# Layer 1's first half ahead of layer 2's crossed half, GpSimd's user weights ahead of the masked product, head parameters in the set-up

**Profiler page.** The page is one execution under the profiler, slowest core; times in us unless marked ns, Lnnn a source line. Parts: engine busy times, 40 slices in busy tenths (PEclk is TensorE's granted clock), DMA queues, the critical chain, the costliest instruction groups (busy, mean ns, idle before and its releaser), DMA issues.

```text
span 340.0 us, 24187 instructions
## 1 busy us (share of the span) xinstructions
PE 325.0 (96%) x10280; PEld 219.0 (64%) x10280; DVE 308.9 (91%) x1475; ACT 257.2 (76%) x523; POOL 178.8 (53%) x204
## 2 busy tenths in 40 slices
PE   4889998999999999999999999999999999999994
PEld 3546575667676677666767667676667666676552
DVE  5779797999999999999999999999999999999781
ACT  1358687888888888888888888888888888888511
POOL 0505365456655566555665666655566555564420
PEclk9999999999999999999999999999999999999995
DMA  6652445455555545665556555555455654455000
GB/s 198 226 142 90 162 144 195 149 159 184 194 198 175 165 168 185 197 191 150 165 186 199 175 153 172 188 195 186 150 170 178 196 187 168 159 176 190 3 4 1
DMA packets 20672, 55.02 MB, mean 162 GB/s; under 512 B 10516, under 2 KB 12180, under 8 KB 20636
## 3 DMA queue, kind: packets, MB, share of 16 engines
q1 hardware_dynamic: 19784, 54.16, 48.4%
q10 hardware_dynamic: 852, 0.47, 0.6%
HBM read 54.01 MB, written 0.60 MB: 161 GB/s over the span
## 4 chain that ended last, share of the span: by engine, by line
PE 91%; DVE 3%; ACT 2%; DMA 1%; issue 1%; SPq 0%; DVEq 0%; ACTq 0%
PE x L729 25%; PE x L754 20%; PE x L781 13%; PE sc L796 12%; PE x L722 7%; PE sc L790 6%; PE x L772 3%; DVE M L452 1%; PE x L822 1%; DMA w<-in_params 1%; ACT G L380 1%; PE sc L694 1%; PE x L698 1%; DVE H L592 1%; DMA cb<-C3a 0%
## 5 line engine op out<-in xcount | busy, mean ns | idle before, releaser
L673 POOL TENSOR_TENSOR Hm<-H,M 128x800 f32<-128x800 f32 x64 | 110.7, 1730 | 132.1 <-issue 103.1
L605 DVE CUSTOM_DVE_ANT_0 junk<-sc,X 128x200 f32<-128x200 f32 x512 | 151.6, 362 | 11.2 <-PE sc L796 4.5
L380 ACT ACTIVATE G<-x 128x800 f32<-128x800 f32 x128 | 107.2, 837 | 31.0 <-PE x L729 26.6
L729 PE MATMUL x<-X,W 64*32 64x200 f32 x4000 | 120.0, 334 | 0.6 <-issue 0.4
L754 PE MATMUL x<-X,W 64*32 64x200 f32 x2048 | 98.2, 348 | 0.9 <-DVE H L592 0.6
L354 ACT ACTIVATE W<-Wc,big 128x192 f32<-128x192 f32 x256 | 94.9, 445 | 5.4 <-POOL Wc L640 5.4
L729 PEld LDWEIGHTS x<-X,W 64*32 64x32 f32 x4000 | 91.3, 137 | 2.3 <-issue 1.5
L754 PEld LDWEIGHTS x<-X,W 64*32 64x32 f32 x2048 | 55.7, 142 | 42.8 <-issue 39.8
L592 DVE SCALAR_TENSOR_TENSOR H<-x,ratio,G 128x400 f32<-128x400 f32 x128 | 75.2, 629 | 6.2 <-ACT G L390 5.4
L390 ACT ACTIVATE G<-x 128x400 f32<-128x400 f32 x128 | 57.5, 502 | 25.9 <-PE x L781 25.9
L452 DVE TENSOR_SCALAR M<-iota,lens_at 128x200 bf16<-128x200 bf16 x256 | 71.3, 340 | 0.0
(11 more groups left out here) (106 smaller groups left out, 92.2 us busy)
## 6 DMA issues: line engine op xcount, KB each, us to landing
X<-in_tokens_t SPq DMA_DIRECT2D x64, 800.0 KB, 4.4
cb<-bias_parts SPq DMA_DIRECT2D x122, 3.0 KB
cb<-bias_parts SPq DMA_DIRECT2D x122, 1.5 KB
bias_parts<-C3a SPq DMA_DIRECT2D x2, 192.0 KB, 2.5
big<-in_cbig ACTq DMA_DIRECT2D x1, 333.5 KB, 3.1
tT<-in_targets SPq DMA_DIRECT2D x1, 256.0 KB, 3.7
UT<-in_heads SPq DMA_DIRECT2D x16, 8.0 KB, 2.7
bias_parts<-C3b SPq DMA_DIRECT2D x1, 192.0 KB, 2.8
```

Source lines behind the costliest of these rows:

```text
L380: nc.scalar.activation(G1[:, s % TURN, a].rearrange("p (n m) -> p n m", n=2), x1[:, :, 0:W2C], ACT.Silu).then_inc(silu1_done, 1)
L605: last = nc.vector.tensor_tensor_reduce(out=junk[:, u], in0=sc[:, 2 * c + a, b * L:b * L + L], in1=X[:, t % TURN, u * L:u * L + L], scale= ...
L673: nc.gpsimd.tensor_tensor(Hm[:, t % TURN], H2[:, t % 2], M2[:, t % TURN], ALU.mult).then_inc(hm_done, 1)
L729: last = mm(x1[at:at + 32, r, c * L:c * L + L], weights(t, r, u, m, m + 1), X[64 * r:64 * r + 64, t % TURN, u * L:u * L + L], start=False, ...
```

**Timings so far.**

- time, median of 3 runs: 342.96 us (341.27 to 343.28)
- profiled execution, its own time: 341.8 us
- its span: 340.0 us
- granted TensorE clock, mean: 0.986
- TensorE busy, whole span: 325.0 us (96%)
- VectorE busy: 308.9 us (91%)
- ScalarE busy: 257.2 us (76%)
- GpSimd busy: 178.8 us (53%)
- from 200 to 300 us: TensorE, VectorE, ScalarE, GpSimd busy: 100.0, 96.8, 84.3, 59.8 us

**Reference program.**

```python
def dice(x, alpha):
    p = sigmoid(x)
    return p * x + (1.0 - p) * alpha * x

def din_attention(target, seq, length, p):
    t = broadcast_to(target[:, None, :], seq.shape)
    inp = concatenate([t, seq, t - seq, t * seq], axis=-1)          # 64
    h = dice(inp @ p['aW1'] + p['ab1'], p['aal1'])                  # 16
    h = dice(h @ p['aW2'] + p['ab2'], p['aal2'])                    # 8
    score = (h @ p['aW3'] + p['ab3'])[..., 0]
    score = where(arange(L)[None, :] < length[:, None], score, 0.0)
    return einsum('bl,bld->bd', score, seq)

pool1 = din_attention(target1_emb, seq1_emb, seq1_len, p)
pool2 = din_attention(target2_emb, seq2_emb, seq2_len, p)
emb = concatenate([user_emb, pool1, target1_emb, pool2, target2_emb], axis=1)
h = dice(emb @ p['mW1'] + p['mb1'], p['mal1'])
h = dice(h @ p['mW2'] + p['mb2'], p['mal2'])
y = sigmoid(h @ p['mW3'] + p['mb3'])
```

**Change tried.** Three things are changed. In TensorE's slot the first half of layer 1 is put ahead of the crossed half of layer 2. GpSimd makes the user weights of tile t + 5 ahead of the masked product of tile t, once the first half of `G2` of tile t is there. The parameters of the head, until now made in seven pieces in steps 24 to 30 of VectorE's loop, are made in one piece ahead of the loop, and their load moves from slot 13 to the set-up; the other late loads move up by one slot, and the masks of the first two tiles stay where they are.

```diff
--- before.py
+++ after.py
@@ -45,7 +45,7 @@
 RS = 6
 T_HEAD = [0, NT // 2 - 2, NT // 2]
 
-S_LATE = list(range(13, 38))
+S_LATE = list(range(13, 37))
 HCOLS = [NU * t for t in T_HEAD]
 
 
@@ -291,6 +291,7 @@
             sp.wait_ge(k8_in, 16)
             for t in range(3):
                 load_x(t)
+            late_parameters(0)
 
             sp.wait_ge(zeroed, 2)
             sp.wait_ge(c3a_ready, 1)
@@ -322,10 +323,10 @@
                     load_biases(s + 4)
                 if s in S_LATE:
                     n = S_LATE.index(s)
-                    if n < 9:
-                        late_parameters(n)
+                    if n < 8:
+                        late_parameters(n + 1)
                     else:
-                        load_users(n - 9)
+                        load_users(n - 8)
             sp.wait_ge(y_ready, 2)
             store_rows(sp, 0)
             sp.wait_ge(y_stored, 16 * 2)
@@ -533,31 +534,19 @@
             chain(nc.vector.reduce_sum(lens_at[:].rearrange("p b t r -> p (b t r)"),
                                        lens_sel[:].rearrange("p b n g -> p (b n) g"), AX_X))
 
+            def head_parameters():
+                of = slice(A_M1, A_M2 + 1)
+                dve.wait_ge(w32_in, 16)
+                nc.vector.tensor_copy(al[:, A_M1:A_M1 + 1], w32[:, MH2 + 1:MH2 + 2])
+                chain(nc.vector.tensor_copy(al[:, A_M2:A_M2 + 1], w16[:, R_MAL2:R_MAL2 + 1]))
+                gate_scales(A_M1, A_M2 + 1)
+                nc.vector.tensor_scalar(W2m[:], w32[:, 0:MH2], beta[:, A_M1:A_M1 + 1], None, ALU.mult)
+                nc.vector.tensor_tensor(w3m[:], w16[:, R_MW3:R_MW3 + 1], beta[:, A_M2:A_M2 + 1], ALU.mult)
+                nc.vector.tensor_scalar(mb3h[:], b1r[:, AH1 + 1:AH1 + 2], 0.5, None, ALU.mult).then_inc(head_scaled, 1)
+
             for t in range(2):
                 mask(t)
-
-            def head_parameters(n):
-
-                of = slice(A_M1, A_M2 + 1)
-                if n == 0:
-                    dve.wait_ge(w32_in, 16)
-                    nc.vector.tensor_copy(al[:, A_M1:A_M1 + 1], w32[:, MH2 + 1:MH2 + 2])
-                    chain(nc.vector.tensor_copy(al[:, A_M2:A_M2 + 1], w16[:, R_MAL2:R_MAL2 + 1]))
-                elif n == 1:
-                    nc.vector.tensor_scalar(is_one[:, of], al[:, of], 1.0, 2.0 ** -30, ALU.is_equal, ALU.mult)
-                    chain(nc.vector.tensor_scalar(beta[:, of], al[:, of], -1.0, 1.0, ALU.mult, ALU.add))
-                elif n == 2:
-                    chain(nc.vector.tensor_tensor(beta[:, of], beta[:, of], is_one[:, of], ALU.add))
-                elif n == 3:
-                    chain(nc.vector.reciprocal(inv_beta[:, of], beta[:, of]))
-                elif n == 4:
-                    chain(nc.vector.tensor_tensor(ratio[:, of], al[:, of], inv_beta[:, of], ALU.mult))
-                elif n == 5:
-                    nc.vector.tensor_scalar(W2m[:], w32[:, 0:MH2], beta[:, A_M1:A_M1 + 1], None, ALU.mult)
-                elif n == 6:
-                    nc.vector.tensor_tensor(w3m[:], w16[:, R_MW3:R_MW3 + 1], beta[:, A_M2:A_M2 + 1], ALU.mult)
-                    nc.vector.tensor_scalar(mb3h[:], b1r[:, AH1 + 1:AH1 + 2], 0.5, None,
-                                            ALU.mult).then_inc(head_scaled, 1)
+            head_parameters()
 
             def gate1_of_head(n):
                 cols = slice(HCOLS[n], HCOLS[n + 1])
@@ -615,8 +604,6 @@
                 if 2 <= s and s + 3 < NT:
 
                     mask(s + 3)
-                if 24 <= s < 31:
-                    head_parameters(s - 24)
             gate1_of_head(0)
             gate1_of_head(1)
             gate2_of_head(0)
@@ -666,14 +653,16 @@
             for t in range(TURN):
                 user_weights(t)
             for t in range(NT):
+                if t + TURN < NT:
+
+                    pool.wait_ge(silu2_done, 2 * t + 1)
+                    user_weights(t + TURN)
                 pool.wait_ge(mask_ready, t + 1)
                 pool.wait_ge(h2_done, 2 * t + 2)
                 if t >= TURN:
                     pool.wait_ge(sc_done, t + 1 - TURN)
                 nc.gpsimd.tensor_tensor(Hm[:, t % TURN], H2[:, t % 2], M2[:, t % TURN],
                                         ALU.mult).then_inc(hm_done, 1)
-                if t + TURN < NT:
-                    user_weights(t + TURN)
                 if 32 <= t < 39:
                     head_weights(t - 32)
 
@@ -876,10 +865,6 @@
                     pe.wait_ge(cb_in[s % TURN], biases)
 
             def slot(s, turn=None):
-                if 1 <= s <= NT:
-                    t = s - 1
-                    gated = [count(2 * t - 1, turn, 2 * TURN), count(2 * t, turn, 2 * TURN)] if t else None
-                    layer2_crossed(t, gated, turn)
                 if s < NT:
                     evacuated = count(2 * s, turn, 2 * TURN)
                     loads(s, turn)
@@ -888,6 +873,10 @@
                     if s >= 1:
                         pe.wait_ge(silu1_done, evacuated)
                     layer1(s, 0)
+                if 1 <= s <= NT:
+                    t = s - 1
+                    gated = [count(2 * t - 1, turn, 2 * TURN), count(2 * t, turn, 2 * TURN)] if t else None
+                    layer2_crossed(t, gated, turn)
                 if 1 <= s <= NT:
                     t = s - 1
                     crossed, activated = count(t + 1, turn, TURN), count(2 * t + 2, turn, 2 * TURN)
```

**After the run.** Run time went up by 3.5%.

The changed kernel took 354.4 us (352.9 to 355.43, four runs) against 342.5 us: a ratio of 1.0347, 95% interval 1.0296 to 1.0399. It is slower by 3.5%. Of the kernel with TensorE's order alone, further down, one run of four was slow (360.74 us), and the median of the other three is 354.45 us. The profiled execution's span is 353.0 us against 340.0, at the same mean granted clock of 0.986.

What follows compares the result with a forecast made beforehand. The prediction took TensorE as the chain at 4.67 us per tile, VectorE with next to no slack; a 4.48 us period gives 0.18 x 60 = 10.8 us, cut to 10 us by close engines: 333.0 us, range 328.5 to 340.0.

Steps and rivals of the forecast that it cites:

- the sum: TensorE's slot: crossed half 0.25 to 0.30 us less, 0.10 us back at once, net 0.15 to 0.20 per tile.
- The forecast's way to the slower side: Crossed half keeps 0.70 us, using half the array anywhere; wait for x1 adds 0.06 per tile: 346.5 us; slower 0.06.
- the crossed half becomes cheap behind layer 1: Layer 2 on TensorE: H is ready long before the crossed half, which costs 0.40 to 0.45 us instead of 0.70.
- what the start of the slot gives back: Behind TensorE's score: the first product waits for x1 to be read; uncovered signal and weight load cost 0.10 us.
- the mask: VectorE: user weights move from under the mask to under the gate, whose duration holds; 4.67 - 0.31 = 4.36 us.
- The head's parameters in the set-up: VectorE: about 1.5 us of small work added in set-up, as much taken from the middle: about zero.

**Why the prediction was wrong.**

**The main cause.** The change puts the crossed half of layer 2 directly ahead of a wait that TensorE makes for those same products. The array runs empty there on every tile: 0.18 us with no product, and then eight bias products that take 0.36 us instead of 0.17, together 0.37 us per tile. In a slot this and 0.22 us at its start outweigh the 0.34 us that the crossed half gives back, and 4.67 us become 4.90. With the new order of TensorE alone the kernel took 355.81 us (ratio 1.041, 1.034 to 1.047), with everything but the order 342.15 us (0.999). The kernel before with only such a wait added behind its crossed half took 361.18 us, 0.31 us more per tile. With the changed kernel's crossed half moved into the middle of layer 1's first half, so that 16 products (as the profile counts them) stand between it and the wait, the time fell from 354.4 to 340.89 us. The forecast was 333.0 us, faster; the measured time is 354.4 us.

**The step that failed first: a wait that the sum did not have.** The sum counted the new neighbour ahead of the crossed half and not the one behind it. The wait for `lin2_done`, the semaphore that the last crossed product raises, stands in the source directly ahead of the rest of layer 2, and it was free before only because 40 products of layer 1 lay over it: no gap stood at it in the profile. The forecast's way to the slower side (the crossed half keeps its 0.70 us and the wait for x1 adds 0.06) gave 346.5 us and had the wrong mechanism too: the crossed half did fall.

The Trainium skill (TensorE: Matmul & The Clock Gate, Step-by-step: what each phase is for) says that the drain of one matmul overlaps the fill of the next, and that an isolated one can't hide it. The trace agrees: the eight bias products of layer 2 cost 0.17 us behind other products and 0.36 us behind the gap. The same page's section on single matmul latency puts the part that doesn't depend on the columns at about 175 ns, for a product that fills the array; an estimate from it for 400 columns at 2.4 GHz is 175 + 167 = 342 ns. The profile has a mean of 341 ns for one bias product of layer 2 in the changed kernel, but the ends of products are modelled there, so the agreement proves little.

**Right: the crossed half becomes cheap behind layer 1.** Forecast 0.40 to 0.45 us, measured 0.36 against 0.70. Before, its price was set by its place, right behind the gated tile. In three slots running it ended 0.70 us behind the end of the gated tile (at 204.10, 208.76 and 213.43 us), and in one of them that tile was late by 0.16 us and the crossed half took 0.86.

**Mis-sized: what the start of the slot gives back.** Forecast 0.10 us for the wait for x1, measured 0.22 (from 0.18 to 0.04 + 0.36). The forecast counted a signal and a weight load, and not that the first eight products behind an interruption take twice as long. With that, even with the wait for `lin2_done` covered the gain is small: the kernel with the crossed half inside layer 1 needs 4.63 us per tile against 4.70, and as its first eight tiles take 3.2 us longer, for a reason that is open, its total of 340.89 us is not told apart from before (ratio 0.9977, 0.9951 to 1.0002). That the wait for x1 has a price was shown by adding it to the kernel before: 348.07 us, 5.9 us more, of which the steady part has 0.05 us per tile; VectorE, late as well there, has a part in it. Putting half of the crossed products between the score and the wait for x1 brought nothing more (340.72 us).

What then holds the start of the slot back is open. The Trainium skill (TensorEngine Tiling (Array Packing), Key Properties) says that a change of tiling mode drains TensorE. The traces are in line with it: behind the score, with tiles of 32 rows by 64 columns, the next weight load, for tiles of 64 by 32, came at 213.35 us, 0.08 us ahead of the score's end, in the kernel before, whose first crossed products had nothing left to wait for, while the next group of the same tiles had its first load at 213.77 us, 0.36 us ahead of the end of the crossed half (214.13); and the score's own eight bias products take 0.30 us where layer 2's take 0.17. No run here changed the tiles of either, so the split between drain and signal isn't shown.

**Right locally and worth nothing: the mask.** The mask fell from 1.12 to 0.81 us as forecast once GpSimd made the user weights beside the gate instead of beside the mask, and the gate kept its 1.18 us. But VectorE was not what set the period: in the kernel with everything but the order changed, the gate waited for ScalarE about 0.25 us per tile, and the period was 4.69 us against 4.70. VectorE's 97% had read as no slack; what set its gate's time was the path from TensorE's layer 2 through ScalarE. The Trainium skill (GPSIMD Engine Reference, Specifications) lists contention of GpSimd with VectorE instructions in a two-port mode or with two SBUF inputs; the mask's two durations fit that, though no run shows which of the two it was, and the gate, with one of its inputs in PSUM, showed none.

**The head's parameters in the set-up.** Forecast about zero. They take VectorE from 24.15 to 25.62 us in the changed kernel. The first gate began at 27.1 us against 25.1 before, but at 27.3 and 26.7 us in two kernels with the set-up of before and at 25.0 in a third; so the 2 us can't be put down to them, and nothing above the spread of the start was seen. What the middle gives back is seen: the 15 steps from the 24th masked product on took 71.4 us before and 70.3 with everything but the order changed.

**What to carry to other kernels.**

Before moving a block of products, read the waits on both sides of its new place, those of TensorE for itself among them: a wait that shows no gap in the profile may be free only because of what stands over it. Price an interruption of TensorE as the gap plus the slow first products behind it (0.18 + 0.19 us here), not as the signal alone. Move a block into the middle of independent products rather than to their end. Time saved on an engine at 97% is a gain only if its idle time does not come back as a wait for another engine.

**What the runs showed of the hardware that was not expected.**

A wait of TensorE for its own last product, with nothing between, cost 0.31 us per tile in the kernel before (gaps of 0.09 and 0.12 us, and 0.18 us of slower products behind them) and 0.37 us in the chain of the changed one (0.18 and 0.19), while TensorE's busy share in the loop only fell to 97.5% in the first case (60 to 160 us) and 95.4% in the second.

Four identical mask instructions took 0.81 us with GpSimd idle and 1.12 to 1.29 us with a GpSimd product of two f32 tiles beside them; a gate of two f32 inputs, one in PSUM, took 1.18 us either way.
